# A fused attention and mixture-of-experts block: the first expert tiles ahead of the tile map, six shared batches behind the experts

**Profile.** How to read it: one execution, slowest core, us unless ns; L and a number is a source line. 1 busy time by engine, 2 the same in 40 slices (tenths; PEclk the granted TensorE clock), 3 DMA queues, 4 the chain that set the end, 5 groups by cost and what they waited for, 6 DMA issues and landing times.

```text
span 398.3 us, 8870 instructions
## 1 busy us (share of the span) xinstructions
PE 370.7 (93%) x2636; PEld 337.4 (85%) x2637; DVE 269.3 (68%) x762; ACT 225.6 (57%) x470; POOL 221.0 (55%) x255
## 2 busy tenths in 40 slices
PE   2899999999999999998989979999999999999980
PEld 2889888898989888896868869899999999988870
DVE  4668597878878787686758655555656565624997
ACT  4763866659393857738265215577667766752210
POOL 3101415766576676646776400666767666672790
PEclk9999999999999999999999999999999999999986
DMA  8998341532606173966675747875566655377996
GB/s 266 386 299 251 147 184 56 209 138 111 236 28 270 47 277 106 370 254 227 186 239 194 207 107 221 282 242 165 166 191 190 187 174 156 133 247 256 411 413 278
DMA packets 43850, 84.71 MB, mean 213 GB/s; under 512 B 6569, under 2 KB 30766, under 8 KB 42288
## 3 DMA queue, kind: packets, MB, share of 16 engines
q1 hardware_dynamic: 36384, 66.94, 50.2%
q0 software_dynamic: 6864, 16.93, 11.4%
q10 hardware_dynamic: 576, 0.53, 0.5%
HBM read 46.06 MB, written 40.27 MB: 217 GB/s over the span
## 4 chain that ended last, share of the span: by engine, by line
PE 80%; DVE 7%; DMA 4%; issue 3%; ACT 2%; SPq 1%; POOL 1%; DVEq 0%; ACTq 0%; POOLq 0%
PE bank L1206 66%; PE bank L1433 4%; PE bank L1213 3%; PE bank L1314 3%; DMA cx<-rows_by_expert 3%; PE bank L1457 2%; DVE res_early L1159 1%; DVE res_middle L1159 1%; DMA wk<-in_L_attn_Wk 1%; SPq L441 1%; ACT cy L808 1%; PE bank L1256 1%; DVE res_late L1031 1%; POOL rows_by_expert L563 0%; POOL we_lo L571 0%
## 5 line engine op out<-in xcount | busy, mean ns | idle before, releaser
L604 POOL DMA_INDIRECT y_by_token<-cy,dest x79 | 77.8, 985 | 57.5 <-ACT cy L808 38.8
L563 POOL DMA_INDIRECT rows_by_expert<-xn,slot x64 | 63.5, 992 | 23.6 <-issue 20.2
L637 ACT ACTIVATE xn<-x,shift,rstd 128x256 f32<-128x256 f32 (+1 forms) x64 | 33.2, 591 | 41.3 <-POOL shift L546 38.7
L1206 PE MATMUL bank<-we_hi,cxT_hi 128*128 x158 | 47.0, 297 | 1.7 <-DVE cxT_lo L840 1.7
L1206 PE MATMUL bank<-we_hi,cxT_lo 128*128 x158 | 45.1, 286 | 0.0
L1206 PE MATMUL bank<-we_lo,cxT_hi 128*128 x158 | 45.1, 285 | 0.0
L1206 PE MATMUL bank<-v_hi,pT_hi 128*128 128x256 f32 x128 | 36.9, 288 | 0.0
L538 POOL TENSOR_SCALAR var_eps<-mean_var 128x4 f32<-128x4 f32 x15 | 3.6, 239 | 59.3 <-DVE mean_var L860 59.0
L1206 PE MATMUL bank<-v_lo,pT_hi 128*128 128x256 f32 x128 | 36.1, 282 | 0.0
L1206 PE MATMUL bank<-v_hi,pT_lo 128*128 128x256 f32 x128 | 36.1, 282 | 0.0
L792 ACT ACTIVATE csilu<-bank 128x256 f32<-128x256 f32 (+1 forms) x40 | 15.2, 381 | 33.6 <-PE bank L1206 33.6
(11 more groups left out here) (232 smaller groups left out, 1205.6 us busy)
## 6 DMA issues: line engine op xcount, KB each, us to landing
cx<-rows_by_expert SPq DMA_DIRECT2D x80, 130.0 KB
y<-y_by_token SPq DMA_DIRECT2D x16, 512.0 KB, 10.8
we_hi_dram<-we_hi_part SPq DMA_DIRECT2D x7, 768.0 KB, 3.9
x<-in_L_attn_x SPq DMA_DIRECT2D x8, 512.0 KB, 7.7
x_dram<-x SPq DMA_DIRECT2D x8, 512.0 KB, 3.2
x2T_dram<-x2T_a SPq DMA_DIRECT2D x3, 1024.0 KB
we_hi<-we_hi_dram SPq DMA_DIRECT2D x1, 3072.0 KB, 11.8
we_raw<-in_L_ffn_Wg SPq DMA_DIRECT2D x16, 128.0 KB, 3.5
```

The lines of the kernel that those rows point to most:

```text
L563: g.indirect_dma_start(rows_by_expert, bass.IndirectOffsetOnAxis(ap=slot[par][:, c:c + 1], axis=0), xn2[par][:, c % NT, :], None).then_inc ...
L604: g.indirect_dma_start(y_by_token, bass.IndirectOffsetOnAxis(ap=dest[m][:, s:s + 1], axis=0), cy[m % 2][:, s, :], None, bounds_check=2 * T ...
L637: last = a.activation(dst[:, j, 0:D], src, ACT.Identity, bias=shift[k][:, j:j + 1], scale=rstd[k][:, j:j + 1])
L1206: last = t_.matmul(dst, l, r, start=(n == 0), stop=(n == 3 * len(terms) - 1))
```

**Old kernel.**

| | before |
|---|---|
| time, median of 3 (lowest to highest) | 399.57 us (398.39 to 401.05) |
| the profiled execution: its own time, its span | 400.1 us, 398.3 us |
| busy: PE, PEld, DVE, ACT, POOL | 370.7, 337.4, 269.3, 225.6, 221.0 us |
| transfers | 84.71 MB, 213 GB/s in the mean |
| chain that ended last | PE 80%, DVE 7%, DMA 4%, issue 3%, ACT 2% |

**Computes.**

```python
x = x + attn(layernorm(x), Wq, Wk, Wv)          # softmax(q k^T) / sqrt(256) @ v
h = layernorm(x)                                # 4096 tokens, D = 256
shared = silu(h @ Sg) * (h @ Su) @ Sd           # hidden size 256
probs = softmax(h @ Wr)                         # 16 experts
topk_p, topk_i = top_k(probs, 2)
routed = sum over the two experts e of topk_p * (silu(h @ Wg[e]) * (h @ Wu[e]) @ Wd[e])   # hidden 128
x = x + routed + shared
```

**Patch.** Six things, in the order of the program:

- Opening: the weights `wq`, `wk`, `wv` are loaded from ScalarE's queue, the first batch of `x` in two halves; 68 matmuls on constants run on TensorE before the first product; the first layer norm is shared out over three engines; `wr`, `sgu`, `sd` are split later.
- Router: `wr_hi` and `wr_lo` lie side by side as one stationary operand of 32 columns. Four matmuls take the place of six, and VectorE adds the two halves when it reads the transposed logits.
- Two shared batches instead of four run ahead of the experts, six behind them, with other buffers and another order of batches.
- Every expert's first tile is a tile at a fixed row, in quads 0 to 3, which need no map. They are loaded when the rows of batches 0 to 5 have been scattered, if each expert then has 128 rows, and otherwise when all have been. The map holds the other 64 tiles; it is made during quads 0 and 1.
- The padding: the first 128 rows of all regions are filled with pad rows at the start of the run, and the tails are filled behind the first expert loads.
- Tail: the loads of expert outputs, of the last shared inputs and of residuals are put in another order, and so are VectorE's additions. All eight sums are made on GpSimd, and the shared product is the last addend of the last batch.

```diff
-    EARLY = 4
-    ORDER = [0, 5, 6, 7, 1, 2, 3, 4]
+    EARLY = 2
+    ORDER = [5, 6, 7, 0, 1, 2, 3, 4]
+    FRONT = E // 4
+    REST = TILES - E
+    SEEN = B - 2
+    WARM = 68
...
         def of_tiles(engine, row, q):
 
+            if isinstance(q, int) and q < FRONT:
+                return [[e * REGION, e * WROW][row] for e in range(4 * q, 4 * q + 4)]
             return nc.values_load_multi_w_load_instructions(
-                tile_map[0:1, row, bass.ds(4 * q, 4)], engines=[engine], min_val=0,
+                tile_map[0:1, row, bass.ds(4 * q - E, 4)], engines=[engine], min_val=0,
...
 (SyncE: the opening)
-            sp.dma_start(x[:, 0, :, :].rearrange("p j d -> p (j d)"), x_v[0]).then_inc(S["x0_in"], 16)
-            sp.dma_start(wq[:, :, :], wq_in.rearrange("(k p) e -> p k e", p=P)).then_inc(S["w_in"], 16)
-            sp.dma_start(wk[:, :, :], wk_in.rearrange("(k p) e -> p k e", p=P)).then_inc(S["w_in"], 16)
-            sp.dma_start(wv[:, :, :], wv_in.rearrange("(k p) e -> p k e", p=P)).then_inc(S["wv_in"], 16)
+            for h in range(2):
+                cols = slice(h * NT * D // 2, (h + 1) * NT * D // 2)
+                sp.dma_start(x[:, 0, :, :].rearrange("p j d -> p (j d)")[:, cols], x_v[0][:, cols])\
+                    .then_inc(S["x0_in" if h == 0 else "x0b_in"], 16)
+            sp.wait_ge(S["w_in"], 16)
+            sp.dma_start(x[:, 1, :, :].rearrange("p j d -> p (j d)"), x_v[1]).then_inc(S["x1_in"], 16)
...
+            sp.wait_ge(S["consts"], 4)
+            sp.dma_start(rows_by_expert[0:E * REGION, :].rearrange("(e r) x -> r e x", r=REGION)[0:P, :, :],
+                         pads[:, :].unsqueeze(1).to_broadcast([P, E, XW])).then_inc(S["zero_fill"], 16)
...
 (SyncE: the loads ahead of and among the quads)
+            sp.wait_ge(S["front_known"], 1)
+            landed = nc.values_load(front_need[0:1, 0:1], engines=[mybir.EngineType.SP],
+                                    min_val=8 * K * NT * SEEN, max_val=8 * K * NT * B)
+            sp.wait_ge(S["scattered0"], landed)
+            sp.wait_ge(S["scattered1"], landed)
             load_quad(0, 0)
             load_quad(1, 1)
+            sp.wait_ge(S["row_end"], 1)
+            pad_tails(sp, mybir.EngineType.SP, 0)
+            load_quad(2, 0)
+            pad_tails(sp, mybir.EngineType.SP, 4)
+            load_quad(3, 1)
+            pad_tails(sp, mybir.EngineType.SP, 8)
+            sp.wait_ge(S["map_ready"], 2)
+            sp.wait_ge(S["zero_fill"], 16 * (E + 2))
+            sp.wait_ge(S["scattered0"], 8 * K * NT * B)
+            sp.wait_ge(S["scattered1"], 8 * K * NT * B)
+            load_quad(4, 0)
+            sp.wait_ge(S["x2T_out"], 16 * (B - 3))
+            sp.wait_ge(S["ddn"], 2 * EARLY)
+            load_x2T(3)
+            load_quad(5, 1)
...
 (SyncE: the tail)
             sp.wait_ge(S["cgu"], 2 * QUADS)
-            load_x2T(EARLY + 2)
+            load_x2T(4)
             sp.wait_ge(S["cdn"], 2 * QUADS)
-            for b in range(EARLY + 2, B):
-                load_residual(b)
-            sp.wait_ge(S["dgu"], FK * (EARLY + 1))
-            load_x2T(EARLY + 3)
+            load_residual(6)
+            load_residual(7)
+            sp.wait_ge(S["dgu"], FK * 3)
+            load_x2T(5)
...
             sp.wait_ge(S["c_out0"], 32 * QUADS)
             sp.wait_ge(S["c_out1"], 32 * QUADS - 16)
-            for b in range(B):
+            for b in range(B // 2):
                 load_y(b)
+            sp.wait_ge(S["dgu"], FK * 4)
+            load_x2T(6)
+            for b in range(B // 2, B):
+                load_y(b)
+            sp.wait_ge(S["dgu"], FK * 5)
+            load_x2T(7)
             for b in range(B - 1):
                 store_final(b)
...
 (VectorE: the tail)
-            between = {EARLY + 2: [0]}
-            behind = {EARLY + 2: [1, 2], EARLY + 3: [3, 4]}
+            behind = {4: [0, 1], 5: [2, 3], 6: [4, 5, 7], 7: [6]}
             for b in range(EARLY, B):
                 d_mul(b, 0)
-                for other in between.get(b, ()):
-                    add_experts(other)
                 d_mul(b, 1)
                 d_h(b)
                 if b > EARLY:
...
                     add_shared(b - 1, res[b - 1])
                 for other in behind.get(b, ()):
                     add_experts(other)
...
 (TensorE: the router)
             def logitsT(i, src, at=2):
-                product(bank[at][0:E, :], [(wr_hi[:, k, :], wr_lo[:, k, :], src[:, 0, k, :], src[:, 1, k, :])
-                                           for k in range(DK)], split="x2l", first=DK * i).then_inc(S["logitsT_done"], 1)
+                for k in range(DK):
+                    pe.wait_ge(S["x2l"], DK * i + k + 1)
+                    t_.matmul(bank[at][0:2 * E, :], wr_both[:, k, :], src[:, 0, k, :], start=(k == 0), stop=False,
+                              skip_group_check=True)
+                    last = t_.matmul(bank[at][0:E, :], wr_hi[:, k, :], src[:, 1, k, :], start=False, stop=(k == DK - 1),
+                                     skip_group_check=True)
+                last.then_inc(S["logitsT_done"], 1)
...
 (TensorE: the opening)
+            pe.wait_ge(S["pool_step"], 3)
+            for n in range(WARM):
+                t_.matmul(bank[7][:, 0:P], ones[:, :], ones[:, :], start=True, stop=True)
             pe.wait_ge(S["wqk_raw_lo"], 2)
...
 (TensorE: between attention and experts)
             d_gu(0, 1)
-            d_gu(1, 0)
-            T2(B - 1, 1)
+            d_gu(1, 0, parts=[0])
+            pe.wait_ge(S["rank_read"], B - 1)
+            T2(B - 1, 1, at=0)
+            d_gu(1, 0, parts=[1])
             d_gu(1, 1, parts=[0])
-            logitsT(B - 1, x2T_e, at=0)
+            pe.wait_ge(S["dhm"], 2)
+            logitsT(B - 1, x2T_c, at=4)
             d_gu(1, 1, parts=[1])
-            pe.wait_ge(S["rank_read"], B - 1)
-            logits(B - 1, at=1)
+            logits(B - 1, at=5)
             d_dn(0)
-            pe.wait_ge(S["logit_read"], B)
-            rank(B - 1, at=0)
-            d_gu(2, 0)
-            d_gu(2, 1)
-            d_dn(1)
-            d_gu(3, 0)
-            pe.wait_ge(S["rank_read"], B)
-            map_rows()
-            d_gu(3, 1)
-            d_dn(2)
-            d_dn(3)
-
-            pe.wait_ge(S["map_ready"], 2)
-            pe.wait_ge(S["we_hi_in"], 64)
-            pe.wait_ge(S["we_l"], B)
+            rank(B - 1, at=2)
...
             c_t(0, 0)
+            d_dn(1)
+            pe.wait_ge(S["rank_read"], B)
+            pe.wait_ge(S["we_hi_in"], 64)
+            pe.wait_ge(S["we_l"], B - 1)
             quads(pe, c_step)
```

More of the change, by code:

```diff
@@ L288, in quads @@
         def quads(eng, step, body=2):
-            for q in range(3):
+            for q in range(7):
                 step(q, q % 4, first=(q == 0))
-            with eng.Fori(0, (QUADS - 4) // body) as u:
-                for q in range(3, 3 + body):
+            with eng.Fori(0, (QUADS - 8) // body) as u:
+                for q in range(7, 7 + body):
                     step(body * u + q, q % 4)
@@ L413, in _ @@
             sp.wait_ge(S["xn2_ready"], B)
+            sp.wait_ge(S["xn2_half"], 1)
             load_weights_hi((B - 1) * NT * D, B * NT * D)
[L416 to L433, removed]
             def load_quad(q, par):
@@ L441, in load_quad @@
                     sp.dma_start(cx[par][:, s, :], rows_by_expert[bass.ds(rows[s], P), :]).then_inc(S[f"cx_in{par}"], 16)
+            sp.wait_ge(S["front_known"], 1)
[3 more added lines that the diff above has]
+            sp.wait_ge(S["scattered1"], landed)
             load_quad(0, 0)
             load_quad(1, 1)
[L446 to L450, removed]
+            sp.wait_ge(S["row_end"], 1)
[13 more added lines that the diff above has]
+            load_quad(5, 1)
+            sp.wait_ge(S["we_l"], B - 1)
+            sp.wait_ge(S["we_hi_out"], 16 * (B - 1))
+            load_residual(2)
+            load_residual(3)
+            load_quad(6, 0)
+            load_residual(4)
+            load_residual(5)
             with sp.Fori(0, (QUADS - 8) // 2) as u:
@@ L591, in step @@
                 scale_shift(i, 1)
-            scale_shift(0, 0)
+                if isinstance(i, int) and i == 1:
+                    pool.wait_ge(S["zero_fill"], 32)
+            hold("pm0", 1)
+            g.tensor_tensor(rstd[0][:, :], var_eps[0][:, :], minus_half[:, :], ALU.pow).then_inc(S["pm0"], 2)
             scale_shift(1, 0)
             batches(pool, step)
+            scatter(B - 2, 0)
             lo_of_last_pair(1).then_inc(S["we_l"], 1)
-            scatter(B - 2, 0)
             scatter(B - 1, 1)
@@ L608, in _ @@
             quads(pool, scatter_outputs, 4)
-            for b in range(B - 1):
+            for b in range(B):
                 pool.wait_ge(S[f"y_in{b}"], 32)
@@ L634, in normalise @@
                         act.wait_ge(S[f"scattered{par}"], (i - par) * (8 * K * NT))
-                for j in range(NT):
```

(114 more changed lines are left out.)

215 lines of the change are left out of this document (109 added, 106 removed).

**After the run.** New time over old: 0.9738, so faster.

| | before | after |
|---|---|---|
| time, median (lowest to highest) | 398.98 us (397.77 to 401.05, 4 executions) | 388.51 us (388.22 to 389.77, 4 executions) |
| ratio, 95% interval | | 0.9738 (0.969 to 0.9787) |
| the profiled execution: its own time, its span | 400.1 us, 398.3 us | 388.26 us, 386.5 us |
| busy: PE, DVE, ACT, POOL | 370.7, 269.3, 225.6, 221.0 us | 370.4, 269.1, 224.4, 221.7 us |
| transfers | 84.71 MB, 213 GB/s | 86.89 MB, 225 GB/s |

What follows compares the result with a forecast made beforehand. TensorE was taken to bound the kernel nearly everywhere. Moving two shared batches (-8.3 us net), the hand-over wait (-3), router (-3.7) and opening (-2.5) sum to -17.5 us, 399.6 to 382.1; predicted 382 us, between 375 and 392.

Steps and rivals of the forecast that it cites:

- -17.0 for the two batches: Between routing and experts: 96 matmuls of two shared batches, 17.0 us, go into the tail; net of the move -8.3 us.
- -3 for the wait: Hand-over: the first expert product starts 3.9 us after the fourth batch's down products; hiding this wait under the last routing saves 3 us.
- the weights' last slice: Hand-over: the last slice of the experts' weights may give back some of the 3 us saved; no size given.
- Router, -3.7 us: Router product: four matmuls of 0.23 us instead of six, in each of eight batches, save 3.7 us.
- Opening, -2.5 us: Start of the kernel: warmed products save 1.1 us, loads on two queues and earlier transposes perhaps 1.4 us.
- 1.1 from warm products: Opening: twelve 256-column products after warming matmuls step by 0.12 us instead of 0.22, saving 1.1 us.
- 1.4 from loads on two queues and earlier transposes: Opening: loading on two queues and transposing earlier save perhaps 1.4 us.
- Tail, +8.7 us: End of the kernel: 36.4 us of TensorE work plus 17.0, plus some 4 us, makes 57 us for 48.3.
- a close of 4 us: End of the tail: the last addition and store take some 4 us after TensorE's work.
- its way to a slower run: Tail bound by transfers, last shared inputs queued behind expert outputs, first tiles waiting for every scatter: about 405 us; slower 0.03.
- the likeliest case: Whole kernel: 382 us, with the tail at 57 us; faster by over 1% at 0.92.

**Why the prediction came out as it did.**

**The main cause.** The kernel is 10.5 us faster (388.51 for 398.98 us, ratio 0.9738) because two of the eight shared batches, 17.0 us of TensorE work, left the hand-over between attention and experts and went into a tail that had room for part of them. The hand-over shrank from 43.22 to 23.58 us, the tail grew from 45.95 to 57.38 us; the shorter attention stretch (-3.45 us) and opening (-1.67 us) give the rest, and the expert stage between hand-over and tail (the quads) took 1.53 us back. What makes the move possible is that each expert's first tile needs neither the map nor the last batch's rows: with one constant altered so that those tiles wait for all rows, the hand-over was 43.41 us and the time 406.18 us, slower than before by a ratio of 1.0187 (1.0128 to 1.0246), though the tail was as full and the shorter attention and opening were kept. Put alone, the move would not pay. The new order of the batches, the padding and the order of the tail's other loads were not run by themselves.

**Why the tail took the two batches for less than their price.** The old tail ended with transfers: TensorE's last product came 10.15 us before the end. With the additions on GpSimd and VectorE cut to a quarter the old kernel took 397.2 us (ratio 0.9967, no difference that can be told), and the end still came 10.87 us behind that product; with the loads of the expert outputs cut as well it took 392.21 us, and the end came 6.77 us behind it. In the changed kernel the transfers are done earlier relative to TensorE, and 3.78 us lie between its last product and the end. So the work up to TensorE's last product grew by 17.80 us (from 388.15 - 352.35 = 35.80 to 382.72 - 329.12 = 53.60), the end behind it shrank by 6.37 us.

Point by point, in the prediction's terms:

- *Hand-over, -17.0 for the two batches and -3 for the wait:* measured -19.64 us. The mechanism was right and the sum nearly so, but the wait was sized too large: TensorE's busy time there fell by 18.25 us (39.40 to 21.15; two router matmuls and the map's transposes left with the two batches), its idle time only by 1.39 us (3.82 to 2.43). What gave part of the wait back is the weights' last slice, as the prediction suspected, though not by a wait for it: GpSimd's subtraction for that slice now ran beside VectorE's one-hot rows of the last batch, which took 2.55 us for 0.33, and TensorE waited 2.1 us for them. In the run whose first tiles waited for all rows the subtraction started behind those rows (206.39 us); they took 0.29 us, and TensorE did not wait for them.
- *Router, -3.7 us:* 14 of the 16 saved matmuls lie in attention, which became 3.45 us shorter; with two matmuls added again in every batch it was 2.96 us longer.
- *Opening, -2.5 us, of it 1.1 from warm products and 1.4 from loads on two queues and earlier transposes:* measured -1.67 us, and its parts were mis-sized both ways. Without the 68 warming matmuls the first attention product came 2.15 us later, since the transposes of `wv` (1.05 us for 0.60) and of the first batch (1.50 us for 1.04) were slower too; the other regrouping gave nothing and cost 0.48 us. That the two misses nearly cancel is luck. One transpose group, that of `wv`, now stands between the first products and the first batch's transposes instead of ahead of both.
- *Tail, +8.7 us:* measured +11.43 us. This is the term that failed. It added TensorE's work of the old tail, the two batches' 17.0 us and a close of 4 us (57.4 us, written as 57), and took TensorE to be busy up to the close. The work came out as added (51.11 us busy for 34.02 + 17.0), the close at 3.78 us. But TensorE stopped once: the last shared batch's inputs, issued behind all sixteen loads of expert outputs, landed 2.49 us late, and this stop is the miss. Behind it, between 370.90 and 374.30 us, the granted clock was 0.50, the 1.2 GHz level, so that the 24 products took 7.22 us (369.42 to 376.64) instead of the 5.6 us that they take at full clock; that is no part of the miss, as the old tail, whose busy time the sum took over, had 3.40 us at 0.51 too. The prediction had named these inputs, queued behind the expert outputs, as its way to a slower run, and left them out of the likeliest case. With them loaded two batches of expert outputs earlier the tail was 2.83 us shorter: the stop and the low stretch were gone, and a wait of 1.5 us for VectorE came up.
- *Quads, no term:* +1.53 us, of which TensorE's idle time is 1.0 (1.72 to 2.72 us): it waited for expert rows three times up to 240 us, 2.3 us in all for 1.2 before. No run took the rest apart, and it stays open.

The sum was -17.5 us and the profiled executions show -11.80: 2.7 us of the gap are the tail, 1.5 the quads, 0.8 the opening, 0.6 the hand-over and router together. The forecast, 382 us within 375 to 392, held the time, with a median 6.5 us above the likeliest value.

**Why the tail's loads come late in it.** The transfers ran at 413 to 416 GB/s from 346 to 366 us in the changed kernel. The Trainium skill's page "DMA: Bandwidth & Descriptors", section "Issuing engines are not separate DMA queues", says that transfers issued from different engines run on the same set of DMA engines. No run here tried the last inputs from another engine's queue; what the trace shows is that they were issued at 349.55 us and landed 19.8 us later, behind the expert outputs. Their place among these decides: moved ahead of the last four of the sixteen loads, they held TensorE up no more.

**What to carry to other kernels.**

Moving work out of a stretch in which an engine is fully busy pays only if the work goes where that engine idles, and if nothing else that it waits for then comes to the surface: check both ends, the place that the work leaves (what fills the wait now?) and the place it goes to (what does it queue behind?). When work is moved under a stream of bulk loads, put the small loads that feed it ahead of the bulk in the queue, and count a stop together with the lower clock behind it. An engine that is busy for 99% of a stretch may still not hold its end; cut its work, then the transfers as well, before you believe either.

**What was not expected of the hardware.**

- In the opening the granted-clock column reads 1.00 for the whole stretch, in the kernel before and without the warming as well, while the 256-column products step by 0.21 us there, which is 1.2 GHz for 256 columns, against 0.12 us behind the warming matmuls. There the steps tell the clock, not the column.
- The clock did not fall with the stop of 2.49 us but behind it: it was 1.00 from 369.40 to 370.90 us, when TensorE worked again, and 0.50 from 370.90 to 374.30 us. In the old tail it was 1.00 for 0.45 us behind a stop of 1.77 us, then 0.51 for 3.40 us.
- VectorE's addition of two 128x1024 tensors takes 1.21 us when GpSimd is idle, and up to 3.43 us while GpSimd sums, whose own sums then take 3.0 us in the mean instead of 2.40 (kernel before):

```profile
377.42 3.43 DVE L1159 TENSOR_TENSOR res_middle<-res_middle,y 128x1024 f32<-128x1024 f32 x1
...
392.06 1.21 DVE L1159 TENSOR_TENSOR res_late<-res_late,y 128x1024 f32<-128x1024 f32 x1
```

  The Trainium skill's page "SBUF — State Buffer", section "Who interferes with whom", says that a VectorE instruction with two SBUF inputs contends with a GpSimd instruction that reads SBUF, because its second input comes through a read interface that the two share. The trace agrees: 3.43 us is nearly the sum of one addition and one sum, 1.21 + 2.40 = 3.61, and the one-hot rows of the changed kernel, which also have two inputs, took 2.55 us for 0.29 beside a GpSimd subtraction.
